# Weight splits of layers 1 and 2 done in pieces a layer ahead and kept in DRAM

## The edit

The raw W1 and W2 of layer l + 1 are loaded at the first step of layer l (for layer 1, once the first splits are done). In each of the next eight steps GpSimd splits one piece of 128 x 512, four of W1 and four of W2: it copies the piece into `piece_hi` and writes the remainder over the raw piece. SyncE stores both to scratch in DRAM. In the last step of the layer SyncE loads the parts of W1 in two halves, each after the last read of that half, and after the last product of the layer those of W2, straight into `w1_hi`, `w1_lo`, `w2_hi` and `w2_lo`. No split is left at the edge, `shift_x` goes back to its usual place there, and the loop over layers is unrolled, with inner loops for the piece steps. Only layer 0 is split in one go, as before. Signatures of `step` on other engines are left out below.

```diff
@@ -63,6 +63,9 @@
         w1_lo = sb("w1_lo", [P, KD, F], F32R)
         w2_hi = sb("w2_hi", [P, KF, D], F32R)
         w2_lo = sb("w2_lo", [P, KF, D], F32R)
+        piece_hi = sb("piece_hi", [P, T], F32R)
+        w1_parts = nc.dram_tensor("w1_parts", [L - 1, 2, KD * F // T, P, T], F32, kind="Internal").ap()
+        w2_parts = nc.dram_tensor("w2_parts", [L - 1, 2, KF * D // T, P, T], F32, kind="Internal").ap()
 
         wi_rows = sb("wi_rows", [P, L, D])
         wj_rows = sb("wj_rows", [P, L, D])
...
@@ -142,6 +145,11 @@
         w1_hi_done = sem("w1_hi_done")
         w2_split = sem("w2_split")
         w2_hi_done = sem("w2_hi_done")
+        piece_hi_done = sem("piece_hi_done")
+        piece_lo_done = sem("piece_lo_done")
+        piece_stored = sem("piece_stored")
+        w1_half_in = [sem("w1_half_in_0"), sem("w1_half_in_1")]
+        w2_parts_in = sem("w2_parts_in")
         c1_done = sem("c1_done")
         dots_done = sem("dots_done")
         neg_si_done = sem("neg_si_done")
...
@@ -194,6 +202,7 @@
         LAST = (L - 1) * NG
         N_ROWS = 5
         N_COLS = 2 * KD + L
+        PIECES = KD * F // T
 
         def group(u):
             return u % NG
...
@@ -219,6 +228,9 @@
         def col(params, u, c):
 
             return params[:, bass.ds(layer(u), 1), c]
+
+        def flat(tile):
+            return tile[:, :, :].rearrange("p a b -> p (a b)")
 
         def by_graph(ap):
             return ap.rearrange("p (b d) -> p b d", b=G)
...
@@ -244,12 +256,17 @@
 
 
             start()
-            step(0, close=False)
-            with eng.Fori(0, L - 1) as l:
-                with eng.Fori(1, NG - 1) as g:
+            step(0, close=False, raw=1)
+            for l in range(L - 1):
+                step(l * NG + 1, piece=(l + 1, 1, 0))
+                with eng.Fori(1, PIECES) as j:
+                    step(l * NG + 1 + j, piece=(l + 1, 1, j))
+                with eng.Fori(0, PIECES) as j:
+                    step(l * NG + 1 + PIECES + j, piece=(l + 1, 2, j))
+                with eng.Fori(1 + 2 * PIECES, NG - 1) as g:
                     step(l * NG + g)
-                step(l * NG + NG - 1, next_w1=l + 1)
-                step(l * NG + NG, next_w2=l + 1)
+                step(l * NG + NG - 1, last_of=l)
+                step(l * NG + NG, first_of=l + 1, raw=l + 2 if l + 2 < L else None)
             step(LAST + 1)
             step(LAST + 2, out=True)
             with eng.Fori(LAST + 3, U - 3) as t:
...
@@ -293,14 +310,40 @@
                              adj[bass.ds(group(u) * G, G), :, :].rearrange("b i j -> i b j")
                              ).then_inc(adj_landed, 16)
 
-            def load_weights(l):
-
-                need(sp, w1_split, l)
-                sp.dma_start(w1_raw[:, :, :], W1[bass.ds(l, 1), :, :].rearrange("o (k p) f -> p (o k) f", p=P)
-                             ).then_inc(w1_in, 16)
-                need(sp, w2_split, l)
-                sp.dma_start(w2_raw[:, :, :], W2[bass.ds(l, 1), :, :].rearrange("o (k p) d -> p (o k) d", p=P)
-                             ).then_inc(w2_in, 16)
+            def load_raw(l):
+
+                if l == 1:
+                    sp.wait_ge(w1_split, 1)
+                    sp.wait_ge(w2_split, 1)
+                else:
+                    sp.wait_ge(piece_stored, 32 * 2 * PIECES * (l - 1))
+                sp.dma_start(w1_raw[:, :, :], W1[l, :, :].rearrange("(k p) f -> p k f", p=P)).then_inc(w1_in, 16)
+                sp.dma_start(w2_raw[:, :, :], W2[l, :, :].rearrange("(k p) d -> p k d", p=P)).then_inc(w2_in, 16)
+
+            def store_piece(l, which, j):
+
+                n = 2 * PIECES * (l - 1) + PIECES * (which - 1) + j
+                parts, raw = (w1_parts, w1_raw) if which == 1 else (w2_parts, w2_raw)
+                sp.wait_ge(piece_hi_done, n + 1)
+                sp.dma_start(parts[l - 1, 0, bass.ds(j, 1), :, :].rearrange("o p f -> p (o f)"), piece_hi[:, :].bitcast(F32)
+                             ).then_inc(piece_stored, 16)
+                hold(sp, piece_lo_done, n + 1)
+                sp.dma_start(parts[l - 1, 1, bass.ds(j, 1), :, :].rearrange("o p f -> p (o f)"),
+                             flat(raw)[:, bass.ds(j * T, T)]).then_inc(piece_stored, 16)
+
+            def load_parts(l):
+
+                sp.wait_ge(piece_stored, 32 * 2 * PIECES * l)
+                for half in range(2):
+                    sp.wait_ge(hid_mm, KF * (l * NG - 1) + (half + 1) * KF // 2)
+                    for part, tile in enumerate((w1_hi, w1_lo)):
+                        sp.dma_start(tile[:, :, half * T:(half + 1) * T].bitcast(F32),
+                                     w1_parts[l - 1, part, :, :, :].rearrange("(k h) p f -> h p k f", k=KD)[half]
+                                     ).then_inc(w1_half_in[half], 16)
+                sp.wait_ge(mlp_mm, 2 * l * NG)
+                for part, tile in enumerate((w2_hi, w2_lo)):
+                    sp.dma_start(flat(tile).rearrange("p (j f) -> p j f", f=T).bitcast(F32),
+                                 w2_parts[l - 1, part, :, :, :].rearrange("j p f -> p j f")).then_inc(w2_parts_in, 16)
 
             def start():
                 def attn_rows(first, last, landed):
...
@@ -329,9 +372,11 @@
                 sp.wait_ge(adj_landed, 32)
 
             def step(t, dots=True, scores=True, mix=True, mlp=True, close=True, out=False, write=False,
-                     next_w1=None, next_w2=None, update=True, before_last=False):
-                if next_w1 is not None:
-                    load_weights(next_w1)
+                     piece=None, last_of=None, first_of=None, raw=None, update=True, before_last=False):
+                if raw is not None:
+                    load_raw(raw)
+                if piece is not None:
+                    store_piece(*piece)
                 if out:
 
                     need(sp, res3_done, t - 2 - LAST)
...
@@ -356,6 +401,8 @@
                 if dots:
 
                     hold(sp, adj_landed, 16 * t + 48)
+                if last_of is not None:
+                    load_parts(last_of + 1)
 
             def finish():
 
...
@@ -386,17 +433,26 @@
                 pool.wait_ge(hi_done, n + 1)
                 pool.tensor_tensor(lo, raw, hi.bitcast(F32), ALU.subtract).then_inc(lo_done, 1)
 
-            def split_w1(l):
-                pool.wait_ge(w1_in, 16 * l + 16)
-
-                hold(pool, hid_mm, l * (NG * KF))
-                split(w1_raw[:, :, :], w1_hi[:, :, :], w1_lo[:, :, :], l, w1_hi_done, w1_split)
-
-            def split_w2(l):
-                pool.wait_ge(w2_in, 16 * l + 16)
-
-                hold(pool, mlp_mm, l * (NG * 2))
-                split(w2_raw[:, :, :], w2_hi[:, :, :], w2_lo[:, :, :], l, w2_hi_done, w2_split)
+            def split_w1():
+                pool.wait_ge(w1_in, 16)
+                split(w1_raw[:, :, :], w1_hi[:, :, :], w1_lo[:, :, :], 0, w1_hi_done, w1_split)
+
+            def split_w2():
+                pool.wait_ge(w2_in, 16)
+                split(w2_raw[:, :, :], w2_hi[:, :, :], w2_lo[:, :, :], 0, w2_hi_done, w2_split)
+
+            def split_piece(l, which, j):
+
+                n = 2 * PIECES * (l - 1) + PIECES * (which - 1) + j
+                raw, landed = (w1_raw, w1_in) if which == 1 else (w2_raw, w2_in)
+                part = flat(raw)[:, bass.ds(j * T, T)]
+                pool.wait_ge(landed, 16 * l + 16)
+
+                hold(pool, piece_stored, 32 * n)
+                pool.tensor_copy(piece_hi[:, :], part).then_inc(piece_hi_done, 1)
+                hold(pool, piece_hi_done, n + 1)
+                pool.tensor_tensor(part.bitcast(F32R), part, piece_hi[:, :].bitcast(F32), ALU.subtract
+                                   ).then_inc(piece_lo_done, 1)
 
             def scales(n, first, moments_done, moments, scratch, norm_step, scratch_used):
 
...
@@ -470,30 +526,25 @@
                                        pattern=[[-1, P]], channel_multiplier=1).then_inc(ident_done, 1)
                 pool.wait_ge(norm_const, 1)
                 offsets(0)
-                split_w1(0)
+                split_w1()
                 offsets(1)
                 scales1(0)
                 pool.wait_ge(rows_in, 16 * N_ROWS)
                 pool.tensor_tensor(c1_rows[:, :, :], c1_rows[:, :, :], b2_rows[:, :, :], ALU.add).then_inc(c1_done, 1)
-                split_w2(0)
+                split_w2()
 
             def step(t, dots=True, scores=True, mix=True, mlp=True, close=True, out=False, write=False,
-                     next_w1=None, next_w2=None, update=True, before_last=False):
-                if next_w2 is not None:
-                    split_w2(next_w2)
+                     piece=None, last_of=None, first_of=None, raw=None, update=True, before_last=False):
                 if mlp:
                     scale_residual(t)
+                if piece is not None:
+                    split_piece(*piece)
                 if scores:
                     offsets(t + 2)
                 if mix:
```

(32 more changed lines are left out.)

## The computation

```python
for l in range(3):
    si = x @ attn_w[l, :d]; sj = x @ attn_w[l, d:]
    scores = leaky(si[:, :, None] + sj[:, None, :] + attn_b[l])      # slope 0.2
    attn = softmax(where(adj + eye > 0, scores, -inf), axis=-1)
    h = layernorm(x + attn @ x, g1[l], beta1[l])
    x = layernorm(h + gelu(h @ W1[l] + b1[l]) @ W2[l] + b2[l], g2[l], beta2[l])
y = layernorm(x_input + x)
```

## Baseline

| | |
|---|---|
| time, median of 3 | 1326.3 us (1326.06 to 1326.61) |
| span of the profiled execution | 1323.2 us |
| TensorE (PE) busy | 1246.7 us, 94% |
| VectorE (DVE) busy | 1042.6 us, 79% |
| ScalarE (ACT) busy | 1067.6 us, 81% |
| GpSimd (POOL) busy | 836.9 us, 63% |
| chain that ended last | PE 91%, issue 3%, DVE 2% |
| mean granted clock of TensorE | 0.983 of full |
| GpSimd `w_hi` split, 128 x 2048, x6 | 1912 ns median |
| GpSimd `w_lo` split, 128 x 2048, x6 | 4560 ns median |

### Profiler output for the unedited kernel

One profiled execution on the slowest core, in us unless ns is written; L12 is line 12 of the kernel. 1 busy time (PEld: TensorE's weight loads), 2 busy tenths in 40 slices (PEclk: granted clock), 3 DMA queues, 4 the chain that ended last, 5 costly groups with the idle time before them and its releaser, 6 DMA issues.

```text
span 1323.2 us, 28854 instructions
## 1 busy us (share of the span) xinstructions
PE 1246.7 (94%) x8256; PEld 1138.1 (86%) x8256; DVE 1042.6 (79%) x2794; ACT 1067.6 (81%) x1917; POOL 836.9 (63%) x916
## 2 busy tenths in 40 slices
PE   1899999999999789999999999969999999999993
PEld 1798999999899679999899999958899999989983
DVE  6777777777777887877777777787789889889856
ACT  1878888888888668888888888857888888888871
POOL 4445656656565846556565655675577777777776
PEclk9999999999999989999999999989999999999997
DMA  8600000000002000000000000200111111112111
GB/s 235 199 9 16 8 8 8 16 8 8 16 8 71 9 9 8 16 8 8 16 8 8 8 16 8 71 8 8 33 56 40 40 63 55 40 50 69 43 54 64
DMA packets 60899, 47.22 MB, mean 36 GB/s; under 512 B 6464, under 2 KB 59456, under 8 KB 60864
## 3 DMA queue, kind: packets, MB, share of 16 engines
q1 hardware_dynamic: 54112, 42.74, 10.3%
q10 hardware_dynamic: 6752, 4.08, 1.1%
HBM read 38.42 MB, written 8.39 MB: 35 GB/s over the span
## 4 chain that ended last, share of the span: by engine, by line
PE 91%; issue 3%; DVE 2%; ACT 1%; ACTq 1%; POOL 1%; DMA 0%; DVEq 0%; POOLq 0%; SPq 0%
PE ps_hid L976 27%; PE ps_hid L980 14%; PE ps_mlp L999 13%; PE ps_mlp L995 13%; PE ps_mlp L994 13%; PE ps_mix L920 5%; PE ps_mix L961 3%; PE ps_scores L939 1%; PE ps_scores L930 1%; ACTq L594 1%; DVE dot_junk L667 1%; ACT z L547 0%; POOL w_raw L429 0%; POOL scratch L411 0%; DVE x_lo L715 0%
## 5 line engine op out<-in xcount | busy, mean ns | idle before, releaser
L994 PE MATMUL ps_mlp<-w_hi,act_hi 128*128 128x256 f32 x1536 | 384.3, 289 | 0.0
L580 ACT ACTIVATE ps_hid<-ps_hid,b_cols 128x512 f32<-128x512 f32 x384 | 254.2, 662 | 148.3 <-PE ps_hid L980 122.7
L995 PE MATMUL ps_mlp<-w_lo,act_hi 128*128 128x256 f32 x1536 | 372.6, 281 | 0.0
L771 DVE TENSOR_TENSOR act_lo<-ps_hid,act_hi 128x512 fp32r<-128x512 f32 x384 | 258.5, 684 | 144.6 <-ACT act_hi L583 139.5
L995 PEld LDWEIGHTS ps_mlp<-w_lo,act_hi 128*128 128x128 f32 x1536 | 289.7, 189 | 0.1
L994 PEld LDWEIGHTS ps_mlp<-w_hi,act_hi 128*128 128x128 f32 x1536 | 289.2, 188 | 0.1
L980 PE MATMUL ps_hid<-ht_lo,w_hi 128*128 128x512 f32 x768 | 242.4, 397 | 24.0 <-DVE ht_lo L763 24.0
L976 PE MATMUL ps_hid<-ht_hi,w_hi 128*128 128x512 f32 x768 | 241.9, 396 | 3.0 <-ACT ht_hi L573 1.9
L976 PE MATMUL ps_hid<-ht_hi,w_lo 128*128 128x512 f32 x768 | 242.1, 396 | 0.0
L583 ACT ACTIVATE act_hi<-ps_hid 128x512 fp32r<-128x512 f32 x384 | 230.0, 599 | 12.1
L268 POOL TENSOR_TENSOR X<-X,g_rows (+2 forms) x46 | 110.6, 2405 | 176.5 <-ACT X L547 176.4
(11 more groups left out here) (69 smaller groups left out, 2030.0 us busy)
## 6 DMA issues: line engine op xcount, KB each, us to landing
adj_in<-in_adj_dram SPq DMA_DIRECT2D x47, 256.0 KB, 2.8
w_raw<-in_x_dram SPq DMA_DIRECT2D x15, 512.0 KB, 3.5
out_dram<-w_raw SPq DMA_DIRECT2D x15, 512.0 KB, 3.3
X<-in_x_dram SPq DMA_DIRECT2D x1, 6144.0 KB, 24.1
w_raw<-in_L_gnn_W_dram SPq DMA_DIRECT2D x4, 1024.0 KB, 6.1
w_raw<-in_L_gnn_W_dram ACTq DMA_DIRECT2D x2, 1024.0 KB, 9.9
X<-in_x_dram SPq DMA_DIRECT2D x3, 512.0 KB, 4.6
X<-in_x_dram SPq DMA_DIRECT2D x1, 1024.0 KB, 14.6
```

The lines of the kernel that those rows point to most:

```text
L580: act.activation(ps_hid[c % 3][:, :], ps_hid[c % 3][:, :], ACT.Gelu, bias=col(b1_cols, u, c)).then_inc(gelu_done, 1)
L771: dve.tensor_tensor(act_lo[:, c, :], ps_hid[c % 3][:, :], act_hi[:, c, :].bitcast(F32), ALU.subtract).then_inc(act_lo_done, 1)
L994: pe.matmul(dst, act_hi[:, c, tok], w2_hi[:, c, :], start=(c == 0), stop=False)
L995: pe.matmul(dst, act_hi[:, c, tok], w2_lo[:, c, :], start=False, stop=False)
```

## Expected

The prediction took TensorE to bound the kernel nearly everywhere, except for its waits at two layer edges. From 1326.3 us it took off 30 us and allowed 1 to 2 us back, giving 1297.5 us, range 1294 to 1306.

## On the chip

New time over old: 0.9779, so faster.

The changed kernel takes 1296.47 us (1296.07 to 1297.27), where the kernel before took 1326.45 us (1326.06 to 1326.97) on the same chip: 30.0 us less. The ratio is 0.9779, with a 95% interval of 0.9767 to 0.9791.

What follows compares the result with a forecast made beforehand.

Steps and rivals of the forecast that it cites:

- What bounds the edge: At each layer edge, GpSimd making w_lo holds a VectorE dot 4.31 us, and TensorE waits 12.0 us for ht_lo.
- The sum: Two layer edges at 15.0 us each, the wait plus a slower TensorE behind it: 30.0 us.
- The pieces: In 16 steps, quarter-tile splits add 1.6 us on GpSimd ahead of the offsets, in a 2.40 us idle gap.
- The reload: At each edge, W2's 2 MB start at unit end, take perhaps 10 us; needed some 13 us into next unit.
- The allowance: 1 to 2 us in all for a late landing, pieces and the start, where the raw load competes with X.
- The strongest way to the other side: Pieces push GpSimd onto dots (26 us), W2 5 us late at two edges (10 us): 1332 us; slower chance 0.03.

## Review

### Why the prediction was right, and where its sizes were off

The prediction was 1297.5 us, 1294 to 1306, and the time is 1296.5 us. The main cause of the gain is that GpSimd's whole-tile splits no longer hold VectorE's dot products at the two layer edges. With two idle whole-tile splits put back on GpSimd in the changed kernel, for which no engine waits, the time went from about 1295 to 1322.7 us, and TensorE again waited 11.4 us an edge for `ht_lo`, which VectorE makes after the dots.

- **What bounds the edge.** The prediction read the cause from two rows that overlap in time: GpSimd making the low parts for 4.59 us, and a VectorE dot of 4.31 us that takes 0.43 us elsewhere. That held. With the dots of the old kernel reading a PSUM tile, and the splits where they were, each dot took 0.42 us beside a subtraction of 4.61 us, and the kernel took 1306.6 us where the old one took 1324.5. So it is not the weights' readiness that TensorE lacked, nor VectorE's own amount of work, but the hold that GpSimd's instructions put on dots with both operands in SBUF. The Trainium skill's page "SBUF — State Buffer" (section "Who interferes with whom") says that a DVE (VectorE) instruction with two SBUF inputs contends with a GpSimd instruction that reads SBUF. The same page of the Trainium skill (section "SBUF: two separate sides") says that whichever of the two starts first gets the port pair that they share for its whole instruction, and the other is blocked. The traces agree for the dots: 4.31 us for one that started 0.57 us behind the subtraction, against 0.42 us with one operand in PSUM.
- **The sum.** It took the price from the period, 15.0 us an edge and 30.0 us in all, and not from the wait alone, which is 24.0 us. Measured 30.0 us; from edge to edge the same dot now moves by 411.5 us, and moved by 426.7. The 3 us an edge beside the wait are TensorE at a lower clock behind it: in the 6.15 us behind a wait of 12.0 us the granted clock was 0.53 of 2.4 GHz, near its lower level of 1.2 GHz, and the products there took 2.8 us more than the same products at the full clock. Over 25.73 us from the first dot of the edge on it was 0.73 before and is 1.00 now.
- **The pieces.** The term was mis-sized: 1.6 us a step on GpSimd, a quarter of the whole-tile rows, against 0.61 + 1.30 = 1.9 us measured. It made no difference, since they sit in a gap of 2.40 us of which 0.79 us stays, and the period of a unit with pieces is 25.71 us, the same as without.
- **The reload.** About 10 us for W2's 2 MB, needed 13 us into the unit: they land 8.5 us after the first issue, and the first product with them starts 12.9 us into the unit, with 4.2 us to spare. No wait of TensorE at an edge is left.
- **The allowance.** The 1 to 2 us set aside for a late landing, for pieces and for the start were not needed; the measured time is 1.0 us under the forecast. The first edge's dots come 1.4 us later in the profile after than before, at 449.80 and 448.38 us. But in the three kernels with idle splits, which are the changed kernel up to the idle splits of that edge, the same dot comes at 448.54, 447.94 and 449.86 us, so the profiles show no cost of the start beyond their own spread. The two profiled executions differ by 28.6 us in span: 2 x 15.2 us at the edges, less those 1.4 us, is 29.0.
- **What the prediction did not separate.** It charged each split alike. With one idle split put back in the place of W1's alone, the kernel took 1311.6 us, 16.8 us more than the changed one; in the place of W2's alone 1297.7 us, 2.9 us more and hardly to be told from nothing; with both 27.4 us more. The W2 split hurt mainly because the W1 split had already pushed the dots into it: together they made TensorE wait 11.4 us an edge, the W1 split alone 6.3, and the 5.1 us between are what the last two dots were held beside the W2 split.

The strongest way to the other side, pieces that slide onto the dots (26 us) and a late W2 (10 us), rested on conditions that didn't arise: from 60 us on, behind the kernel's start, no dot takes more than 0.57 us, and the median is 0.42 us. No run made the pieces later or the reload slower, so what either would cost is not shown.

### What to carry to other kernels

When one VectorE instruction lasts many times its usual length, look at what GpSimd runs in that very stretch: here eight dots of 0.4 us became 17.0 us under instructions of 2 to 4.6 us, and the wait showed on a third engine. Place GpSimd's long SBUF work where VectorE reads PSUM or where GpSimd waits anyway; cutting it short in the same place won only 10.8 of 29.3 us, because GpSimd itself then ran late: its subtraction took 6.9 us and not 4.6, and TensorE waited 2.6 us an edge for the split parts and 3.4 us for `z` behind them. Price a stall by the period of the loop with and without it, since the wait of TensorE alone (24.0 of 30.0 us) leaves out the slow clock behind it.

### What was not expected of the hardware

- VectorE gets through one instruction between two of GpSimd: at the edge of the kernel before, the dots end one by one, each just after a GpSimd instruction. With the splits cut into eighths a dot took 0.95 us, and GpSimd's eighth of the subtraction had a median of 0.91 us beside the dots, where it was 0.72 us in the kernel's start. The hold goes both ways.
- Even an instruction of 128 x 4 elements, `neg_si`, took 2.39 us and not 0.22 us beside a GpSimd instruction. It reads two operands from SBUF, `si_raw` and `bias_attn`, as the held dots do. The statistics read one tensor from SBUF and write to SBUF (128 x 256, 0.41 us), and none of the 448 took more than 0.43 us in the kernel before, though four of them ran from 470.02 us on beside a GpSimd instruction of 2.39 us. No run varied the operands of `neg_si`, so it is not shown that the second one is what has it held.
